# Moving the softmax sums of the first attention behind the next step's scores

## The edit

The matmuls of the sums leave `pv` and become `pv_sums`, which is called in the next step (an even one), behind that step's scores. The last matmul of the numerators gets a semaphore of its own (`num`), and VectorE reads the numerators on it before it waits for `pv`, which the sums still signal. Three semaphores of VectorE's reciprocal chain become one with three counts. The number and the shapes of all instructions that compute stay the same.

```diff
 (VectorE, att_out)
-                v.wait_ge(*at("pv", m))
+                v.wait_ge(*at("num", m))
                 if (T, c) == (0, 0):
                     v.wait_ge(*at("ec"))
                 v.tensor_scalar(NM, PB(6, 0, w), ECOL, None, ALU.mult).then_inc(*up("pvn", T, c))
+                v.wait_ge(*at("pv", m))
                 if w == 512:
                     v.tensor_scalar(DN[:, 0:256], PB(7, 0, 256), ECOL, None, ALU.mult).then_inc(*up("pvf", T, c))
...
 (TensorE, pv)
-                            t.matmul(PB(6, 0, w)[p0:p0 + width, :], VB((s + d) * k + x, 128 * c + p0, width),
+                            op = t.matmul(PB(6, 0, w)[p0:p0 + width, :], VB((s + d) * k + x, 128 * c + p0, width),
...
+                op.then_inc(*up("num", m + 1))
+
+            def pv_sums(m):
+
+                T, c, s = STEPS[m]
+                w = TILES[T][1]
+                first, last = s == 0, s + 1 == SPP[T] - 1
                 if first and m:
                     t.wait_ge(*at("pvf", T if c else T - 1, (c - 1) % 8))
                 sums = sums_by_quarter if w == 512 else sums_by_head
...
 (TensorE, loop over the steps)
                 if n % 2 and 3 <= n < NST + 2:
                     pv(n - 3)
+                if n % 2 == 0 and 4 <= n < NST + 3:
+                    pv_sums(n - 4)
                 beside(n)
```

More of the change, by code:

```diff
@@ L1146, in att_out @@
                     v.wait_ge(*at("pvf", T, c))
[L1147 to L1150, removed]
+                    v.reciprocal(DN[:, 0:256], DN[:, 0:256]).then_inc(*up("rcp", T, c, 0))
+                    v.wait_ge(*at("rcp", T, c, 0))
+                    v.tensor_copy(DN[:, 256:512], DN[:, 0:256]).then_inc(*up("rcp", T, c, 1))
+                    v.wait_ge(*at("rcp", T, c, 1))
                     for to, of, a in ((32, 0, 0), (96, 64, 0), (0, 32, 256), (64, 96, 256)):
                         op = v.tensor_copy(DN[to:to + 32, a:a + 256], DN[of:of + 32, a:a + 256])
-                    op.then_inc(*up("rfull", T, c))
-                    v.wait_ge(*at("rfull", T, c))
+                    op.then_inc(*up("rcp", T, c, 2))
+                    v.wait_ge(*at("rcp", T, c, 2))
                 else:
@@ L1329, in pv @@
                             a = (p0 // 64) * 512 + x * w
-                            t.matmul(PB(6, 0, w)[p0:p0 + width, :], VB((s + d) * k + x, 128 * c + p0, width),
-                                     EXPS(m + d)[:, a:a + w],
-                                     start=(first and d == 0 and x == 0), stop=(last and d == 1 and x == k - 1),
-                                     tile_position=(0, p0))
+                            op = t.matmul(PB(6, 0, w)[p0:p0 + width, :], VB((s + d) * k + x, 128 * c + p0, width),
+                                          EXPS(m + d)[:, a:a + w],
+                                          start=(first and d == 0 and x == 0), stop=(last and d == 1 and x == k - 1),
+                                          tile_position=(0, p0))
+                op.then_inc(*up("num", m + 1))
[3 more added lines that the diff above has]
+                first, last = s == 0, s + 1 == SPP[T] - 1
                 if first and m:
```

## The computation

```python
q = quat_norm(quat_linear(x, qW, qb)); k = quat_norm(quat_linear(x, kW, kb)); v = quat_linear(x, vW, vb)
scores = jnp.einsum('bthd,bshd->bhts', q_, k_) * scale
scores = scores + jnp.mean(jnp.sin(J[:T])) * 0.1
attn = jax.nn.softmax(scores, axis=-1)
out = jnp.einsum('bhts,bshd->bthd', attn, v_).reshape(B, T, D)
...
x = _layernorm(x + quat_linear(out, oW, ob))
x = _layernorm(x + mx_quantized_linear(x, weight, bias))
x = _layernorm(x + windowed_attention(x))       # layer 1: 256 keys a query
x = _layernorm(x + sigmoid_gated_ffn(x))
```

## Where the time went without the edit

| | before |
|---|---|
| time, median of 3 | 1923.56 us (1919.94 to 1991.39) |
| span of the profiled execution | 1920.9 us on core 6 (1911.7 to 1920.9 over the cores) |
| TensorE matmuls busy | 1695.2 us, 88% |
| ScalarE busy | 1487.2 us, 77% |
| VectorE busy | 1073.1 us, 56% |
| exponentials of the first attention | x1088, from 270.1 to 1338.9 us |
| granted TensorE clock, mean of core 6 | 0.986 |

### One profiled run, no edit

The page is one execution under the profiler, slowest core; times in us unless marked ns, Lnnn a source line. Parts: engine busy times, 40 slices in busy tenths (PEclk is TensorE's granted clock), DMA queues, the critical chain, the costliest instruction groups (busy, mean ns, idle before and its releaser), DMA issues.

```text
span 1920.9 us, 51979 instructions; the slowest of 8 cores (1911.7 to 1920.9 us)
## 1 busy us (share of the span) xinstructions
PE 1695.2 (88%) x18913; PEld 783.2 (41%) x19118; DVE 1073.1 (56%) x1740; ACT 1487.2 (77%) x2137; POOL 486.4 (25%) x370
## 2 busy tenths in 40 slices
PE   4999988998988989889888889898887899999995
PEld 1444444333333333333333333333445555665553
DVE  5645546565634355632546325563673677777772
ACT  2332257999999999999999999999226788888872
POOL 4000001211210110100111002103010577777775
PEclk9999999999999999999999999999998899999998
DMA  8332330223051110020100203205806111111101
GB/s 110 88 44 29 49 60 21 66 52 84 21 161 35 53 48 24 26 78 5 51 24 21 84 2 71 49 18 136 145 12 120 38 35 46 46 46 46 46 35 45
DMA packets 72103, 104.24 MB, mean 54 GB/s; under 512 B 29857, under 2 KB 54561, under 8 KB 70578
## 3 DMA queue, kind: packets, MB, share of 16 engines
q1 hardware_dynamic: 45186, 66.72, 11.2%
q0 software_dynamic: 26672, 34.18, 10.8%
HBM read 96.20 MB, written 22.02 MB: 62 GB/s over the span
## 4 chain that ended last, share of the span: by engine, by line
PE 43%; ACT 36%; issue 11%; DVE 5%; DMA 2%; POOL 1%; ACTq 1%; DVEq 0%; POOLq 0%
ACT TE L855 32%; PE PALL L1280 12%; PE PALL L1451 9%; PE PALL L1293 5%; PE PALL L1330 4%; PE PALL L1352 2%; DMA TE<-XF 2%; PE PALL L1369 2%; PE PALL L1488 2%; PE PALL L1418 2%; PE PALL L1311 1%; DVE SMALL L1227 1%; PE PALL L1498 1%; PE PALL L1469 1%; ACT TY L870 1%
## 5 line engine op out<-in xcount | busy, mean ns | idle before, releaser
L855 ACT ACTIVATE TE<-PALL 128x1024 bf16<-128x1024 f32 x1088 | 1031.0, 1023 | 42.3 <-PE PALL L1293 37.3
L1293 PE MATMUL PALL<-TE,TY 64*128 64x512 bf16 (+1 forms) x2560 | 422.5, 352 | 93.7 <-ACT TE L855 92.2
L1330 PE MATMUL PALL<-TE,TY 128*32 128x512 bf16 (+1 forms) x4608 | 336.1, 367 | 2.2 <-DVE TY L1143 1.5
L1293 PEld LDWEIGHTS PALL<-TE,TY 64*128 64x128 bf16 x2560 | 122.1, 93 | 400.1 <-issue 396.0
L1311 PE MATMUL PALL<-TE,TY 128*32 128x256 bf16 x4096 | 200.6, 273 | 0.0
L1143 DVE TENSOR_SCALAR TY<-PALL,BIASB 128x512 f32<-128x512 f32 (+1 forms) x40 | 26.8, 671 | 274.4 <-PE PALL L1311 246.5
L870 ACT ACTIVATE TY<-PALL,SMALL 128x384 bf16<-128x384 f32 x272 | 155.6, 582 | 26.9 <-DVE SMALL L1188 26.8
L795 ACT ACTIVATE TX<-PALL,BIASB 128x512 f32<-128x512 f32 (+1 forms) x80 | 50.5, 652 | 143.6 <-PE PALL L1280 143.2
L1311 PEld LDWEIGHTS PALL<-TE,TY 128*32 128x32 bf16 x4096 | 109.9, 97 | 111.2 <-issue 3.8
L1188 DVE TENSOR_REDUCE SMALL<-PALL 128x2 f32<-128x768 f32 x136 | 129.8, 955 | 41.2 <-PE PALL L1476 29.8
L1280 PE MATMUL PALL<-TE 128*128 128x512 bf16 (+1 forms) x628 | 130.0, 367 | 21.8 <-DMA TE<-XF 21.1
(11 more groups left out here) (153 smaller groups left out, 2484.0 us busy)
## 6 DMA issues: line engine op xcount, KB each, us to landing
TE<-WOD SPq DMA_DIRECT2D x5, 2048.0 KB, 8.0
TX<-XST SPq DMA_DIRECT2D x17, 512.0 KB, 3.4
TY<-Y2SP POOLq DMA_DIRECT2D x17, 512.0 KB, 3.5
YOUT<-TY SPq DMA_DIRECT2D x17, 512.0 KB, 2.6
TE<-FWD SPq DMA_DIRECT2D x4, 2048.0 KB, 8.3
Y2SP<-TY SPq DMA_DIRECT2D x17, 256.0 KB, 2.1
TE<-XF POOLq DMA_DIRECT2D x8, 512.0 KB, 9.9
TY<-XF POOLq DMA_DIRECT2D x8, 512.0 KB, 9.8
```

Source lines behind the costliest of these rows:

```text
L855: s.activation(EXPS(m), PB(2 * (m % 2), 0, 1024), AF.Exp, scale=0.125).then_inc(*up("exp", m))
L1293: op = t.matmul(PB(2 * (m % 2) + hh, x * w, w), KB(c, (s * k + x) * 128, 128, 64 * hh, 64), QB(c, 0, w, 64 * hh, 64), start=True, stop=Tru ...
L1330: t.matmul(PB(6, 0, w)[p0:p0 + width, :], VB((s + d) * k + x, 128 * c + p0, width), EXPS(m + d)[:, a:a + w], start=(first and d == 0 and x ...
```

## Expected

The prediction took ScalarE's exponentials as the bound, busy 1031.0 us and idle 42.3 before them, 37.3 of that waiting for scores. Recovering a quarter, about 9 us, gave 1914 us, range 1904 to 1925.

## Timing with the edit

Run time went up by 1.5%.

The kernel after takes 1950.88 us (median of 4 runs, 1950.04 to 1951.52), the kernel before 1923.55 us. The ratio is 1.0147, with a 95% interval of 1.0134 to 1.0160: the change makes the kernel 27 us slower. Slow runs, over 1.5% above the fastest of their kernel, such as the 1991.39 us of the kernel before, are left out of every ratio.

A forecast was written before the change was run, and what follows sets the result against it.

The forecast's parts named there:

- The change removes no work: Attention steps on TensorE: the sums only move from the odd steps into the even steps, which carry less.
- 0.2 to 0.4 us a gap: Between two steps' scores: each gap where ScalarE idles should lose this much; most steps have no gap and win nothing.
- Hardly anything is left: Middle tiles of the attention: 240 us hold 236.41 of exponentials, so only 3.6 us of ScalarE are idle.
- A quarter of the 37.3 us: ScalarE's waits for scores: about 9 us recovered and passed on to the kernel's end.
- the prediction's example: Around 904 us: sums at 903.28, another product, next scores only at 904.14, ScalarE idle for 0.48 until 904.68.
- TensorE is nearly full: First, small tile: longer gaps, 5.4 of 30 us idle, but TensorE also waits for VectorE, so moving helps only partly.
- The named danger: VectorE's wait ending 40 passes: sums 0.945 us later delay TensorE's transposes; a third of 38 us reaching exponentials gives 1936 us.
- The slack of ScalarE's ring of six buffers: Buffers of the exponentials: the one that the later sums release is needed only two steps after them.

## Looking back

### Why the prediction was wrong

**The main cause of the slowdown, as measured.** Moving the sums away from the numerators splits one run of 128\*32 matmuls into two, with scores of another tile shape (64\*128) between them. TensorE pays 0.10 to 0.11 us for each such change of shape: the numerators cost 0.45 us with the sums behind them and 0.55 us with scores behind them. 254 of the 512 pairs of steps hold a product in the even step, and in these TensorE's own chain is what sets the pace: the pairs read block by block went from 1.95 to 2.06 us, with no wait of TensorE in them. The kernel went from 1923.55 to 1950.88 us. When the sums kept their new place but got the shape of the product next to them (two matmuls of 128x128 in place of eight of 128x32, over as many columns, which leaves part of the sums out), so that the number of changes in these pairs was that of before, the kernel took 1923.16 us; the same sums in the old place, next to numerators of another shape, took 1961.31 us. With the sums of the new place parted by the product, one change more, it took 1985.75 us. A place that costs nothing in one shape and 27 us in another leaves only the shape.

**The step that failed: "The change removes no work", the matmuls only trade places and so cost the same in either.** The prediction counted only what could be won at 0.2 to 0.4 us a gap, and took the sums as 0.39 us wherever they stand. That length is not their price in the stream: the price is the distance to the next start, and it depends on the neighbour's shape. TensorE's busy time of 1695.2 us rose to 1770.4 with the same matmuls. Two groups of one shape standing side by side had been a saving that the kernel before made, and the change gave it up in all 544 pairs of steps. It cost time where TensorE had no slack, above all in the 254 pairs with a product in the even step.

**"Hardly anything is left" in the middle tiles, since ScalarE is busy 236.41 of 240 us.** This was misread. Exponentials overlap at their ends: one lasts 1.02 us, but four in a row take 3.78, so they can start every 0.92 us ((3.78 - 1.02) / 3). 252 of them in 240 us are 0.952 each. The view shows idle time only when the distance exceeds the full 1.02 us, and so ScalarE looked bound by itself while the pairs with a product ran at TensorE's 1.95 us, above the 1.84 that two exponentials need. Something that lengthened TensorE's chain was bound to show at once, and it did: the 167 pairs with an output projection or quantized product in the even step went from 1.937 to 2.049 us in the mean. In all 254 pairs with a product there, idle time before exponentials was 3.5 us in sum before and 27.1 after (core 0).

**The gaps themselves.** A quarter of the 37.3 us that ScalarE waited for scores was to come back, about 9 us. These waits were 39.9 us after the change, not fewer. There was a gain: the 217 pairs without a product shortened from 1.873 to 1.841 us, 7 us in all. The direction was right there, but that 7 is near 9 is luck: these pairs held 1.2 us of idle time before exponentials (core 0), and their gain came out of distances between starts that the view shows as no gap. Against it stood 29.5 us in the other pairs. With the sums in the new place and in the product's shape, the gain stands alone: the large tiles took 986.3 us, 7 less than before. The pairs with the product in the odd step, from which the prediction's example was taken (sums, another product and the next scores around 904 us, with ScalarE idle for 0.48), are only 23 and did not move (2.091 and 2.087); that the added changes paid back what the shorter odd step gave is likely, but no run tests it alone.

**"TensorE is nearly full" in the first tile, so moving helps only in part.** It did not help: 73.6 us became 77.4 in the median of the cores, and 72.5 became 73.7 on cores with a granted clock of 1.00 there.

**The named danger, VectorE's later wait for the sums at the end of each of 40 passes, priced at 1936 us.** It did not come about. With the signal and the waits of VectorE changed and the sums in the old place the kernel took 1923.88 us; with the sums in the new place, and so the later wait too, but in the product's shape, 1923.16 us. The time did end on the slower side, through another mechanism.

**The slack of ScalarE's ring of six buffers** was as said: the kernel with the sums in the new place and the product's shape (1923.16 us) releases its buffers as late as after, without loss.

**The range**, 1904 to 1925, ended 26 us short of the 1950.88 measured, since no term of the sum allowed for a price of the move itself.

### What to carry to other kernels

Count the changes of tile shape in the order of TensorE's matmuls before and after a reordering; each was 0.1 us here, and matmuls of one shape are worth keeping together, or a moved group worth putting next to one that has its shape. Read a block's price from the start of the next block, and an engine's slack from the distance of its starts against its best back-to-back distance, not from its busy share. But keep what stands between two links of a ping-pong shorter than the partner's work: bunching it to save a change of shape cost 62 us here.

### What the runs showed of the hardware

- A change between 64\*128, 128\*32 and 128\*128 matmuls costs 0.10 to 0.12 us at the full clock, in each combination seen: numerators 0.45 to 0.55 us, sums 0.22 to 0.34. Behind a block of the same shape the weight loads start 0.11 to 0.22 us ahead of the matmuls; behind one of another shape they start with them, in nine of ten cases less than 0.04 ahead. No such cost shows between matmuls of one shape that write different PSUM banks (numerators to bank 6 and sums to 7; sums to 7 and products to 4 and 5).
- Two matmuls of 128x128 over 256 columns and eight of 128x32 over 256, four at a time, cost the same in the stream: 0.33 us ahead of scores in both (1001.94 to 1002.27, and 1020.34 to 1020.66, which is 0.32). The eight weight loads of the second stood under the numerators before them (from 1020.12, 0.22 us ahead).
- ScalarE starts an exponential of 128x1024 every 0.92 us although one lasts 1.02; the profile then shows no idle time for distances up to 1.02. Its mean length was 1044 to 1046 ns in the three kernels that have sums and no numerators behind the even step's scores (1923, 1951 and 1986 us), and 1022 or 1023 in the others; no run here says why.
